# Symmetric attention scores: tiles kept and transposed, first and last batch reordered

**Trace summary.** One profiled execution on the slowest core, in us unless ns is written; L12 is line 12 of the kernel. 1 busy time (PEld: TensorE's weight loads), 2 busy tenths in 40 slices (PEclk: granted clock), 3 DMA queues, 4 the chain that ended last, 5 costly groups with the idle time before them and its releaser, 6 DMA issues.

```text
span 465.3 us, 13211 instructions
## 1 busy us (share of the span) xinstructions
PE 426.6 (92%) x5456; PEld 327.6 (70%) x5456; DVE 375.3 (81%) x855; ACT 255.9 (55%) x418; POOL 99.8 (21%) x161
## 2 busy tenths in 40 slices
PE   6688779989998999999998999999998999699991
PEld 6676669765977669775977669775987767475841
DVE  0447788988889988999889988999789979968823
ACT  2255756573654765466664755476664755336252
POOL 0100001140102501135103501125103511015162
PEclk9788999999999999999999999999999999889996
DMA  9988318997699969996799979998499765934011
GB/s 232 239 228 206 115 48 186 238 244 197 173 251 239 243 152 226 218 247 205 212 246 234 226 178 236 232 230 242 116 229 246 194 184 168 274 105 121 20 45 45
DMA packets 88955, 89.20 MB, mean 192 GB/s; under 512 B 6464, under 2 KB 80704, under 8 KB 88896
## 3 DMA queue, kind: packets, MB, share of 16 engines
q1 hardware_dynamic: 88208, 88.04, 78.9%
q10 hardware_dynamic: 688, 0.33, 0.3%
HBM read 84.15 MB, written 4.19 MB: 190 GB/s over the span
## 4 chain that ended last, share of the span: by engine, by line
PE 63%; DVE 21%; issue 6%; ACT 6%; DMA 2%; POOL 1%; ACTq 0%; DVEq 0%; POOLq 0%
PE h_ps L363 17%; PE bank_u L377 17%; PE s_ps L341 5%; PE s_ps L343 5%; DVE score L717 4%; PE s_ps L342 4%; DVE p_t L727 4%; ACT score L526 3%; PE bank_e L299 3%; DVE adj_t L739 2%; DVE square L750 2%; PE bank_e L326 2%; PE bank_e L290 2%; DMA wa_sb<-in_L_gnn_W_a_dram 2%; PE bank_e L397 2%
## 5 line engine op out<-in xcount | busy, mean ns | idle before, releaser
L717 DVE CUSTOM_DVE_ANT_0 score<-score,maskadd 128x1024 f32<-128x1024 f32 x64 | 78.2, 1223 | 50.8 <-ACT score L526 50.8
L530 ACT ACTIVATE score<-score,neg_max 128x1024 f32<-128x1024 f32 x64 | 73.5, 1149 | 75.2 <-DVE neg_max L717 75.2
L377 PE MATMUL bank_u<-adj_t,x 128*128 128x512 f32 x240 | 106.8, 592 | 0.2 <-DVE z L801 0.2
L526 ACT ACTIVATE score<-s_ps 128x1024 f32<-128x1024 f32 x64 | 65.4, 1022 | 65.6 <-PE s_ps L343 64.3
L363 PEld LDWEIGHTS h_ps<-x_rep,p_t 32*128 32x128 f32 x3072 | 91.4, 188 | 13.5 <-issue 12.8
L363 PE MATMUL h_ps<-x_rep,p_t 32*128 32x129 f32 x3072 | 98.7, 276 | 1.2 <-issue 1.2
L377 PEld LDWEIGHTS bank_u<-adj_t,x 128*128 128x128 f32 x240 | 44.9, 190 | 48.7 <-issue 46.4
L739 DVE STREAM_TRANSPOSE adj_t<-adj_quad 128x1024 f32<-128x1024 f32 x64 | 78.3, 1231 | 0.2
L727 DVE STREAM_TRANSPOSE p_t<-score 128x1024 f32<-128x1024 f32 x64 | 77.7, 1214 | 0.6
L341 PE MATMUL s_ps<-xs_hi 128*128 128x512 f32 x128 | 60.9, 476 | 3.5 <-DVE xs_lo L758 2.1
L645 POOL TENSOR_SCALAR var_eps<-mv 128x4 f32<-128x4 f32 x32 | 10.2, 317 | 217.9 <-DVE mv L768 217.4
(11 more groups left out here) (88 smaller groups left out, 484.2 us busy)
## 6 DMA issues: line engine op xcount, KB each, us to landing
adj_nat<-in_adj_dram SPq DMA_DIRECT2D x64, 512.0 KB, 7.7
adj_quad<-in_adj_dram SPq DMA_DIRECT2D x112, 256.0 KB, 5.3
x_rep<-in_x_dram SPq DMA_DIRECT2D x96, 128.0 KB, 5.6
adj_quad<-in_adj_dram SPq DMA_DIRECT2D x32, 128.0 KB, 2.8
x_nat<-in_x_dram SPq DMA_DIRECT2D x30, 128.0 KB, 6.0
out_dram<-z SPq DMA_DIRECT2D x56, 64.0 KB, 3.1
out_dram<-x1b SPq DMA_DIRECT2D x8, 64.0 KB, 1.7
x_nat<-in_x_dram ACTq DMA_DIRECT2D x2, 128.0 KB, 3.6
```

What stands on the lines that cost most here:

```text
L377: mm = pe.matmul(dst[:], x1[:, m, :], adj_t[:, (j * 2 + half) % RING, m, :], start=(m == 0), stop=(m == T - 1))
L526: nc.scalar.activation(score[:, i % 2], s_ps[:], ACT.Prelu, alpha=SLOPE).then_inc(leaky_ready, 1)
L530: nc.scalar.activation(score[:, i % 2], score[:, i % 2], ACT.Exp, scale=-1.0, bias=neg_max[:, j % 2, i:i + 1]).then_inc(exp_ready, 1)
L717: nc.vector.tensor_tensor_reduce(score[:, i % 2], score[:, i % 2], maskadd[:, i % 2], -1.0, TOP, ALU.add, ALU.min, neg_max[:, j % 2, i:i + ...
```

**Timings so far.**

- median of 3: 465.65 us (465.56 to 466.61)
- the profiled execution: its own time: 467.07 us
- its span in the trace: 465.3 us
- PE busy: 426.6 us (92%)
- PE weight loads: 327.6 us (70%)
- VectorE busy: 375.3 us (81%)
- ScalarE busy: 255.9 us (55%)
- read from HBM: 84.15 MB
- chain that ended last: PE 63%, DVE 21%, issue 6%, ACT 6%, DMA 2%

**Task.**

```python
Xp = jnp.einsum('bnf,fo->bno', x, W_a)
A = jnp.einsum('bno,bmo->bnm', Xp, Xp)
mag = jnp.linalg.norm(A, axis=2, keepdims=True)
A = A / (mag * jnp.swapaxes(mag, 1, 2))          # symmetric in n and m
e = jnp.where(A >= 0, A, -0.2 * A)               # the slope is negative
att = jax.nn.softmax(jnp.where(adj > 0, e, MASK_VAL), axis=2)
h = jax.nn.elu(jnp.einsum('bnm,bmf->bnf', att, x) + bias0)
x1 = layernorm(x + h)
g = jnp.einsum('bnm,bmo->bno', adj, jnp.einsum('bni,io->bno', x1, weight)) + bias1
out = layernorm(x1 + g)
```

**Patch.**

- **Scores.** Four rectified score tiles (tiles 0 to 3 of the batch) are kept in `score`; a fifth buffer serves tiles 4 to 7. A block of 128 x 128 whose mirror image lies in a kept tile is transposed by TensorE out of `score` into `s_ps`; the others are multiplied. The rectifier has a negative slope, so its results are not negative, and a second application leaves the transposed blocks as they are. Tiles 0, 1, 2, 3 multiply 8, 7, 6, 5 blocks of columns and transpose 0, 1, 2, 3; tiles 4 to 7 multiply 4 and transpose 4.
- **Masked scores.** Mask, maximum and exponential now write `masked` (two buffers) and leave `score` untouched.
- **Buffers and loads.** `adj_nat` has three buffers instead of four; `adj_quad` three of one tile instead of two of two tiles, loaded tile by tile with 128 KB a transfer.
- **First batch.** It has a loop of its own: the exponential of a tile is issued after the rectifier of the next one, and the preparation of batch 1 is placed otherwise. The load of `w_a` is issued before the ScalarE queue's part of `x`, and the loads of `adj` wait for `x`.
- **Last batch.** Half of an aggregation is moved earlier, the first projection is done before the last two products of the second aggregation, two of the last four row groups are normalised by VectorE beside ScalarE, and the last stores go out on two queues.

```diff
-    NAT = 4
-    QUAD = 2
+    NAT = 3
+    QUAD = 3
+    KEPT = 4
...
+        score = sb("score", [P, KEPT + 1, N])
+        masked = sb("masked", [P, 2, N])
...
             load_x(sp, 0, (0, 2))
+            sp.wait_ge(x_in[0], Q * 16)
             load_nat(0)
...
             def scores(j, i):
                 if i == 0:
+                    pe.wait_ge(xs_hi_ready, (j + 1) * 2)
+                if j + i > 0:
+                    pe.wait_ge(leaky_ready, j * T + i)
+                own = blocks(hi_lo(xs_hi, j))[:, block_of(i)], blocks(hi_lo(xs_lo, j))[:, block_of(i)]
+                hi, lo = blocks(hi_lo(xs_hi, j)), blocks(hi_lo(xs_lo, j))
+                done = [block_of(t) for t in range(min(i, KEPT))]
+                spans = {0: (slice(0, 4), slice(4, 8)), 1: (slice(1, 4), slice(4, 8)), 2: (slice(1, 4, 2), slice(4, 8)),
+                         3: (slice(1, 4, 2), slice(5, 8))}.get(i, (slice(1, 4, 2), slice(5, 8, 2)))
+                to = blocks(s_ps[:])
+                for cols in spans:
+                    pe.matmul(to[:, cols], own[0], hi[:, cols], start=True, stop=False)
+                if i == 0:
                     taken(("xsT", j, 0))
                     taken(("xsT", j, 1))
-                rows_i = slice(first_row(i), first_row(i) + P)
-                hi, lo = xs_hi[:, j % 2], xs_lo[:, j % 2]
-                for hf in range(2):
-                    cols = slice(hf * HN, (hf + 1) * HN)
-                    pe.matmul(s_ps[:, cols], hi[:, rows_i], hi[:, cols], start=True, stop=False)
-                    pe.matmul(s_ps[:, cols], hi[:, rows_i], lo[:, cols], start=False, stop=False)
-                    mm = pe.matmul(s_ps[:, cols], lo[:, rows_i], hi[:, cols], start=False, stop=True)
+                for cols in spans:
+                    pe.matmul(to[:, cols], own[0], lo[:, cols], start=False, stop=False)
+                    mm = pe.matmul(to[:, cols], own[1], hi[:, cols], start=False, stop=True)
+                for t, col in enumerate(done):
+                    mm = pe.transpose(to[:, col], score[:, t, block_of(i) * P:(block_of(i) + 1) * P], ident[:])
                 mm.then_inc(score_full, 1)
...
+            for i in range(T):          # ScalarE, first batch
+                if i == 7:
+                    high_xsT(1, 0)
+                leaky(0, i)
+                if i > 0:
+                    exp_of_scores(0, i - 1)
...
             for half in range(2):
                 aggregate(B - 1, half, 0, HT)
-            for half in range(2):
-                aggregate(B - 1, half, HT, T)
-            for half in range(2):
-                project(B - 1, half)
+            aggregate(B - 1, 0, HT, T)
+            aggregate(B - 1, 1, HT, HT + 2)
+            project(B - 1, 0)
+            aggregate(B - 1, 1, HT + 2, T)
+            project(B - 1, 1)
...
+            act.dma_start(wa_sb[:], w_a).then_inc(wa_in, 16)
             load_x(act, 0, (1, 3))
-            act.dma_start(wa_sb[:], w_a).then_inc(wa_in, 16)
...
+            dve.wait_ge(shift_ready[1], B * 2)
+            for r in range(HT + 2, T):
+                last = nc.vector.tensor_scalar(x1b[:, r, :], x1b[:, r, :], rstd[:, 1, r:r + 1], shift[:, 1, r:r + 1],
+                                               ALU.mult, ALU.add)
+            last.then_inc(out_second, 1)
```

More of the change, by code:

```diff
@@ L28, in gnn_kernel, with block_of, blocks, hi_lo @@
     RING = 3
-    NAT = 4
-    QUAD = 2
+    NAT = 3
+    QUAD = 3
+    KEPT = 4
     def first_row(t):
         return (t % HT) * QN + (t // HT) * P
+    def block_of(t):
+        return first_row(t) // P
+    def blocks(flat):
+        return flat.rearrange("p (b c) -> p b c", c=P)
+    def hi_lo(tile, j):
+        return tile[:, j % 2]
+    def kept(i):
+        return min(i, KEPT)
     uses = {b: [] for b in ("e", "u", "h0", "h1", "h2", "h3", "s0", "s1")}
@@ L184, in load_x, with store_last @@
                 eng.dma_start(x_nat[q * S:(q + 1) * S, j % RING, :, 0:F], rows(x, j, q, 0, T)).then_inc(x_in[j % RING], 16)
+        def store_last(eng, groups):
+            eng.wait_ge(out_ready, B * 2)
+            eng.wait_ge(out_second, 1)
+            for q in groups:
+                eng.dma_start(rows(out, B - 1, q, HT, T), x1b[q * S:(q + 1) * S, HT:T, :]).then_inc(out_done[1], 16)
         @block.sync
@@ L190, in load_nat, with load_quad @@
                 sp.dma_start(adj_nat[:, k % NAT], adj[j, first_row(t):first_row(t) + P, :]).then_inc(nat_in[k % NAT], 16)
[L192 to L203, removed]
+            def load_quad(m):
+                j, c = m // T, m % T
+                first = c % HT * QN + c // HT * P
                 for q in (0, 2, 1, 3):
-                    sp.dma_start(adj_quad[q * S:(q + 1) * S, n % QUAD].rearrange("r u b k -> r (u b) k"),
-                                 adj[j, c * QN:(c + 1) * QN, q * QN:(q + 1) * QN]
-                                 .rearrange("(b r) k -> r b k", r=S)).then_inc(quad_in[n % QUAD], 16)
+                    sp.dma_start(adj_quad[q * S:(q + 1) * S, m % QUAD],
+                                 adj[j, first:first + P, q * QN:(q + 1) * QN]
+                                 .rearrange("(b r) k -> r b k", r=S)).then_inc(quad_in[m % QUAD], 16)
             def load_rep(j, s):
@@ L245, in _ @@
                         load_nat(k + NAT)
-                    if k == 2:
-                        load_quad(1)
+                    if k in (2, 3):
+                        load_quad(k - 1)
                     for m in turns[k] if k < B * T else ():
-                        if m % 2 == 1 and m // 2 + QUAD < B * Q:
+                        if m + QUAD < B * T:
                             sp.wait_ge(adjt_ready, m + 1)
-                            load_quad(m // 2 + QUAD)
+                            load_quad(m + QUAD)
                     if i == 4 and j + 2 < B:
@@ L258, in _ @@
                     if i == 7 and 2 <= j <= B + 1:
-                        for half in range(2):
-                            store_out(j - 2, half)
+                        store_out(j - 2, 0)
+                        if j <= B:
+                            store_out(j - 2, 1)
+                        else:
+                            store_last(sp, (0, 2))
             for half in range(2):
@@ L416, in _ @@
                 prep_xsT(0, g)
-            for j in range(B):
-                last, old, nxt = j > 1, j > 0, j + 1 < B
+            for i in range(T):
+                scores(0, i)
+                if i == 0:
+                    prep_xT(1, 0)
+                    prep_xT(1, 1)
+                if i == 1:
+                    prep_xp(1, 0)
+                    prep_xp(1, 1)
+                if i == 2:
+                    prep_gram(1)
+                if i == 3:
+                    prep_xpT(1, 0)
+                    prep_xpT(1, 1)
+                if i == 4:
+                    prep_y(1, 0)
+                    prep_y(1, 1)
+                if i == 5:
+                    attend(0, 0, 0, 12)
+                if i == 6:
+                    attend(0, 0, 12, 22)
+                    prep_xsT(1, 0)
+                if i == 7:
+                    prep_xsT(1, 1)
+                    attend(0, 0, 22, C)
+            for j in range(1, B):
+                last, nxt = j > 1, j + 1 < B
                 for i in range(T):
@@ L452, in _ @@
                             prep_y(j + 1, 1)
-                        if old:
-                            attend(j, 0, 0, 12)
-                        if last:
+                        else:
+                            aggregate(j - 1, 1, 0, HT)
+                        attend(j, 0, 0, 12)
+                        if last and nxt:
                             project(j - 2, 1)
                     if i == 5:
[L458 to L461, removed]
+                        attend(j, 0, 12, 26)
                         if nxt:
@@ L464, in _ @@
                     if i == 6:
[L465 to L469, removed]
+                        aggregate(j - 1, 0, HT, T)
+                        attend(j, 0, 26, C)
                         if nxt:
@@ L545, in take_u @@
                 cols = u_t[:].rearrange("p (t q i) -> p t q i", t=T, q=Q)
[L546 to L551, removed]
+                nc.scalar.copy(cols[:, half * HT:(half + 1) * HT], bank[b].rearrange("p (q t i) -> p t q i", q=Q, t=HT)
+                               ).then_inc(bank_taken[b], 1)
             def normalise(dst, src, layer, j, g, done):
@@ L570, in _ @@
                 high_xsT(0, g)
-            for j in range(B):
-                last, old, nxt = j > 1, j > 0, j + 1 < B
+            for i in range(T):
+                if i == 7:
+                    high_xsT(1, 0)
+                leaky(0, i)
+                if i > 0:
+                    exp_of_scores(0, i - 1)
+                if i == 0:
+                    take_xT(1, 0)
+                    take_xT(1, 1)
+                if i == 1:
+                    take_xp(1, 0)
+                    take_xp(1, 1)
+                if i == 2:
```

(62 more changed lines are left out.)

72 lines of the change are left out of this document (28 added, 44 removed).

**Outcome.** The edit saved 2.8% of the run time.

The changed kernel takes 453.68 us (median of 4, 449.02 to 454.69) against 465.61 us: a ratio of 0.9722, 95% interval 0.9655 to 0.979. It is faster by 12 us, or 2.8%. The execution that was traced was the quickest of them, 449.02 us with a span of 447.2 us, against 467.07 and 465.3 us before; its stages therefore add up to 18.1 us of gain. A second trace of the changed kernel, of 454.0 us, stands with the experiments. Ratios and their intervals leave out runs that are over 1.5% longer than the quickest of the same kernel.

The account below looks back on a forecast made before the run. TensorE was taken to bound the middle batches (busy 50.76 of 52 us), no engine the first batch. Gains of 7 + 3 + 1.5 + 2 = 13.5 us gave 452.5 us, range 446 to 459.5.

Parts of the forecast that it names:

- The scores: Middle batches: 42 blocks multiplied instead of 64, 22 transposes added; about 1.0 us less TensorE a batch, 7 us over seven batches.
- the 0.02 us that I had added to each product of 256 columns: Score products: 256 columns hardly cost just half of 512; 0.02 us more on each of 30, 0.6 us a batch.
- VectorE's 47 us is far enough below to let it through: Middle batches: VectorE, busy 46.84 of 52 us, lets TensorE's saving of about 1.0 us a batch through.
- The first batch: Batch 0, bound by no engine: the exponential behind the next rectifier takes half of the gap, 3 us.
- The start: Start of the kernel: TensorE waits 1.86 us for w_a; the earlier load gives 1.5 us.
- The tail: End of the kernel: earlier projection, split normalisation and second store queue together give some 2 us.
- the earlier projection: Tail: the last sum started behind the first half's statistics; projecting earlier gives 1 us.
- The split of the normalisation: Tail: the last normalisation takes 1.65 us on ScalarE alone; splitting it gives 0.8 us.
- the second store queue: Tail: a second queue for the last stores gives 0.4 us.
- The way to the other side: Batches: VectorE waits for adj or narrow products cost like wide; each 1 to 2 us longer, about 470 us; slower 0.07.

**Why the prediction was right, and which of its terms were not.**

The kernel became 12 us faster (453.7 us against 465.6), where 13.5 us had been forecast, 452.5 us with a range of 446 to 459.5. The cause is a sum of parts, as forecast. TensorE has less to do in the scores, which alone gave 4.5 us, and in the first batch tiles follow each other more closely, which gave some 4 us. The rest belongs to start and tail, where the stages are 3.3 and 1.6 us shorter, though the times with either put back alone do not show it. So the terms have other sizes than forecast, and they offset each other. That the time came within 1.2 us of the forecast is in part luck.

**The scores: forecast 7 us, shown 4 to 5 us.** The forecast was 1.0 us less on TensorE in each of seven batches, all of it reaching the time because VectorE was less busy. The symmetric scores alone, with start, first batch and tail in the old order, gave a ratio of 0.9903 (0.9867 to 0.9938), 4.5 us. With every block multiplied again and the rest of the change kept, the kernel took 458.8 us, 5.1 us more than changed. The first half of the argument was a little low: TensorE's busy time in a middle batch fell by 1.26 us, from 51.32 to 50.06, which lies between the forecast 1.0 us and the 1.7 us that it would be without the 0.02 us that I had added to each product of 256 columns (they follow each other after 0.12 us, half of one of 512). The step that failed is the one from there to the time: "VectorE's 47 us is far enough below to let it through". TensorE's waits for VectorE grew from 0.5 to 0.9 us (the transpose of `p` ahead of the attention) and from 0.8 to 1.0 us (the sums of squares that hold a PSUM bank ahead of the projection), so a batch took 51.9 us instead of 52.6, 0.65 us less. The growth of the second wait, 0.2 us, is not the scores' doing: with every block multiplied it was 1.0 us too. An engine that is busy for 90% of a batch can still deliver single results late. With half of the transposes of `adj` left out VectorE had 4.4 to 4.9 us less to do in a batch, and the first of the two waits went away; the second did not. Of the three batches that were relieved throughout, the one in which VectorE never waited for `adj` came to 51.1 us; one with 3.2 us of such waits stayed at 51.8, and one had 52.5, with a gap of TensorE of 1.4 us whose cause is open. In the first two batches the lighter scores gave nothing: with them alone these took 90.2 us, as before (90.0). A wait of TensorE at the start of batch 1 had grown there from 2.1 to 3.4 us and was followed by half clock, which took back what the scores gave, as far as one trace shows.

**The first batch: forecast 3 us, shown some 4 us.** The forecast was that half of the idle time of the first batch would go when the exponential of a tile stands behind the next rectifier. With the first batch put back into the old order the kernel took 457.1 us (ratio 0.9811, 0.9747 to 0.9875) and batches 0 and 1 took 90.2 us; with the new order they took 83.9 to 86.7. The mechanism was the forecast one for the first tiles of the batch: its first rectifiers, 4.1 to 4.4 us apart before, came to be 2.9 to 3.1 us apart. The size came about otherwise than argued. The idle time had been read from a window that ran 9 us into batch 1, and over batch 0 alone VectorE was busy for 25.6 and not 29.4 us of some 36. And what batch 0 won in its tiles it partly lost in a new wait of 3.2 us for `xs_lo` at its end, while batch 1 lost its wait of up to 3.4 us for the last transpose of `p`; that exchange was not in the forecast.

**The start: forecast 1.5 us, 4.5 us in the stage.** The wait of 1.86 us for `w_a` was seen. What was missed is the clock behind it. Right after that wait the granted clock was 0.71 and 0.79 from 9 to 16 us, and 1.00 there in the changed kernel: the 16 products after the wait took 2.75 us and now 2.02. The step that failed is that a wait costs its own length. With the old order of these loads alone the clock fell again, to 0.51, and the first rectifier came at 25.6 us instead of 22.0 to 22.7. Missed too is 0.8 us of the other 1.3 us: the first score product no longer waits for the low parts of `xs`. The timed runs of the kernel with the old loads, 452.3 us (450.3 to 462.8), do not confirm that the 3.3 us reach the end; that part is shown for the stage only.

The Trainium skill, "TensorE: Matmul & The Clock Gate", section "HAM oscillation — how this bites in real kernels", tells of a kernel whose TensorE waits some 3 to 5 us for transfers between its bursts, is throttled back there and starts the next burst cold. The traces agree in kind, with waits of some 3 us around the start of batch 1 followed by 0.50 to 0.61. They differ from it at the start: the wait of 1.86 us, shorter than those in the Trainium skill, was followed by 0.71 all the same. It is not a certainty for such short waits: the kernel before waited 2.1 us at the start of batch 1 and went on at 1.00.

**The tail: forecast 2 us, shown 1.6 us.** The stretch from the last aggregations on takes 17.5 to 17.6 us in all six traces with the new order and 19.1 to 19.2 in the three with the old one. The term that was wrong is the 1 us for the earlier projection: the last sum moved by less than 0.1 us. The split of the normalisation gave 0.8 us as forecast, the second store queue 0.7 instead of 0.4. Timed, 1.6 us is lost in the spread (451.8 us with the old tail).

**The way to the other side,** batches that get 1 to 2 us longer because the loads of `adj` come late or narrow products cost as much as wide ones, did not open. DMA engines were as busy as before (0.93 against 0.97 in the batch shown), VectorE waited for `adj` for 0.2 us in the five middle batches of the first trace, and narrow products cost no more than their share. The loads are near their limit all the same: in one batch of the kernel with the lighter VectorE they took back what it had won.

**What moves from run to run** is, for the larger part, the clock in the last batch and at the start of batch 1. Two traces of the same changed kernel, 447.2 and 452.2 us, differ by 1.3 us in batch 1 and by 1.7 us in the last one, where the same wait of TensorE of 2.5 us was followed by a clock of 1.00 in one and 0.50 in the other. The other 2 us lie in batch 0 and one middle batch. Of them 1.6 us are gaps of TensorE inside the attention, for which the profile names no releaser; their cause is open. The trace of before has a slow spell too: in the last batch TensorE waited 3.9 us for the transpose of `p`, then 64 weight loads took 3.5 us that take 1.9 us at full clock. Such spells are a part of why the first pair of traces shows 18 us and the medians show 12.

**What to carry to other kernels.**

Work taken from the bounding engine is worth what remains after its waits. Add busy time and waits of one period, and ask of each wait whether it goes when the other engine has less to do; here one of two did. A wait of TensorE in a start, between two phases or in a tail is to be priced with a possible slow stretch behind it: here waits of 1.9 to 3.9 us were followed by half clock in most traces, not in all. Such waits are often a better target than work in the steady state: the reorderings gave 7 to 8 us, the 22 dropped blocks a batch 4 to 5. Judge changes of 1 to 2 us by stages between fixed events of a trace when the times spread by up to 9 us, put the cuts where a wait cannot move from one stage into the next, and never judge by one trace of a stage in which the clock falls in some runs only.

**What the runs showed of the hardware.**

- A f32r product with a new 128 x 128 weight load costs in proportion to its columns down to 256: in middle batches at full clock the next one starts after 0.12 us for 256, 0.17 to 0.18 for 384, 0.23 to 0.24 for 512.
- Float32 128 x 128 transposes on TensorE are recorded with 272 ns each, and yet four of them, from the first start to the last end, take 0.60 us, so they start some 0.11 us apart. The Trainium skill, "TensorE: Matmul & The Clock Gate", section "Part 4: PE-mode transpose", gives about 275 ns for a bf16 one in a kernel; the length agrees, but it is not what a transpose adds to a busy TensorE.
- Waits of TensorE of one length (2.5 us in the last batch) were followed by full clock in some traces (1.00) and by half clock in others (0.50 and 0.51); the two traces of the changed kernel show one of each.
